# Graph layer behind a layer norm: means subtracted on ACT, all scaling on VectorE, other places for sums and rests

## The diff under test

On ACT the first two slices no longer take the square of (x + the negative mean) straight from x; ACT writes x minus mean to h_sb (Identity with a bias), then squares h_sb a slice at a time. ACT scales nothing afterwards; VectorE scales all four slices. VectorE sums the first slice of x ahead of the row pointers, and subtracts the mean of the fourth slice ahead of the first pointers. On ACT part 0 is taken ahead of the copies of counts, part 1 behind the third copy. On VectorE the rest of h moves from behind batch 1 to behind batch 0, the rest of the rest from behind batch 3 to behind batch 4. In double tile 1 TensorE does the first 20 high sums before the first counts, and waits for part 2 only at the low sums.

```diff
@@ scalar
-                for s in range(ACT_SLICES):
-                    act.wait_ge(mean_made, s + 1)
-                    for t in range(CUTS[s], CUTS[s + 1]):
-                        last = nc.scalar.activation(sq_sb[:, t, :], x_sb[:, t, :], ACT.Square, bias=mean[:, t:t + 1])
-                    last.then_inc(squared, 1)
-                for s in range(ACT_SLICES, SLICES):
+                for s in range(SLICES):
                     at = slice(CUTS[s], CUTS[s + 1])
-                    act.wait_ge(mean_sub, s - ACT_SLICES + 1)
+                    if s < ACT_SLICES:
+                        act.wait_ge(mean_made, s + 1)
+                        for t in range(CUTS[s], CUTS[s + 1]):
+                            last = nc.scalar.activation(h_sb[:, t, :], x_sb[:, t, :], ACT.Identity, bias=mean[:, t:t + 1])
+                        last.then_inc(centered, 1)
+                        act.wait_ge(centered, s + 1)
+                    else:
+                        act.wait_ge(mean_sub, s - ACT_SLICES + 1)
                     nc.scalar.activation(sq_sb[:, at, :], h_sb[:, at, :], ACT.Square).then_inc(squared, 1)
...
-                def scale():
-                    act.wait_ge(scale_made, 1)
-                    for s in range(ACT_SLICES):
-                        for t in range(CUTS[s], CUTS[s + 1]):
-                            last = nc.scalar.activation(h_sb[:, t, :], x_sb[:, t, :], ACT.Relu,
-                                                        bias=shift[:, t:t + 1], scale=rstd[:, t:t + 1])
-                        last.then_inc(h_scaled, 1)
...
                 take_codes(0)
-                scale()
+                take_part(0)
...
                         if j == 0 and u == 2:
-                            take_part(0)
-                        if j == 0 and u == 5:
                             take_part(1)
@@ vector
                     chain(nc.vector.reciprocal(rstd[:, :], std[:, :]))
-                    by_act = slice(0, CUTS[ACT_SLICES])
-                    nc.vector.tensor_tensor(shift[:, by_act], mean[:, by_act], rstd[:, by_act], ALU.mult).then_inc(scale_made, 1)
-                    for s in range(ACT_SLICES, SLICES):
+                    for s in range(SLICES):
...
                 pack_src()
+                sum_features(0)
                 take_rows()
-                for s in range(ACT_SLICES):
-                    find_mean(s).then_inc(mean_made, 1)
-                for s in range(ACT_SLICES, SLICES - 1):
+                negative_mean(0).then_inc(mean_made, 1)
+                sum_features(1)
+                negative_mean(1).then_inc(mean_made, 1)
+                for s in range(ACT_SLICES, SLICES):
                     subtract_mean(s)
+                variance(0)
                 count_below(0)
                 set_pointers(0)
-                subtract_mean(SLICES - 1)
-                for s in range(SLICES):
+                for s in range(1, SLICES):
                     variance(s)
...
-                        if j == 0 and b == 1:
+                        if j == 0 and b == 0:
                             rest_of_h()
-                        if j == 0 and b == 3:
+                        if j == 0 and b == 4:
                             rest_of_rest()
@@ tensor
-                        for u in range(3 * v, 3 * v + 3):
-                            if j < DTS and u < steps_of(j):
+                        sums_first = j == 1 and v == 0
+                        if j < DTS and not sums_first:
+                            for u in range(3 * v, min(3 * v + 3, steps_of(j))):
                                 count(j, u)
...
                                 if m == 0:
                                     pe.wait_ge(part_made, 2)
-                                    pe.wait_ge(rest_in_parts, 1)
...
                             high_sums(m, range(HIGH[v], HIGH[v + 1]))
+                            if sums_first:
+                                for u in range(3):
+                                    count(j, u)
...
                             if LOW[v] < LOW[v + 1]:
+                                if m == 0:
+                                    pe.wait_ge(rest_in_parts, 1)
                                 last = low_sums(m, range(LOW[v], LOW[v + 1]))
```

More of the change, by code:

```diff
@@ L170, in build_gnn_layer @@
         mean = sb("mean", [P, NT])
-        shift = sb("shift", [P, NT])
         var = sb("var", [P, NT])
@@ L230, in build_gnn_layer @@
         first_made, rows_found, rows_made_idx = sem("first_made"), sem("rows_found"), sem("rows_made_idx")
[L231 to L234, removed]
+        mean_made, centered, mean_sub, squared, var_made, std_made = (
+            sem("mean_made"), sem("centered"), sem("mean_sub"), sem("squared"), sem("var_made"), sem("std_made"))
+        h_made, h_out, part_made, rest_made = sem("h_made"), sem("h_out"), sem("part_made"), sem("rest_made")
         rest_in_parts = sem("rest_in_parts")
@@ L341, in _ @@
                                      dst[E - 1:E].rearrange("(p e) -> p e", e=1)).then_inc(next_in, 16)
-                        sp.wait_ge(h_made, SLICES - ACT_SLICES)
-                        sp.wait_ge(h_scaled, ACT_SLICES)
+                        sp.wait_ge(h_made, SLICES)
                         sp.dma_start(h_dram.rearrange("(t p) f -> p t f", p=P), h_sb[:, :, :]).then_inc(h_out, 16)
@@ L374, in root @@
                                          scale=1.0 / F).then_inc(std_made, 1)
-                def scale():
-                    act.wait_ge(scale_made, 1)
-                    for s in range(ACT_SLICES):
-                        for t in range(CUTS[s], CUTS[s + 1]):
-                            last = nc.scalar.activation(h_sb[:, t, :], x_sb[:, t, :], ACT.Relu,
-                                                        bias=shift[:, t:t + 1], scale=rstd[:, t:t + 1])
-                        last.then_inc(h_scaled, 1)
                 def take_part(part):
                     if part == 0:
-                        act.wait_ge(h_made, SLICES - ACT_SLICES)
-                        act.wait_ge(h_scaled, ACT_SLICES)
+                        act.wait_ge(h_made, SLICES)
                         nc.scalar.copy(h_parts[:, :, 0, :], tops(h_sb)).then_inc(part_made, 1)
@@ L555, in add_bias @@
                     tiles = slice(2 * f, 2 * f + tiles_in(f))
+                    pool.wait_ge(centered, ACT_SLICES)
                     pool.wait_ge(mean_sub, SLICES - ACT_SLICES)
-                    pool.wait_ge(h_scaled, ACT_SLICES)
                     pool.wait_ge(w_in, 80)
@@ L596, in per_node, with sum_features @@
                     return bc(ap[:, CUTS[s]:CUTS[s + 1]].rearrange("p (t o) -> p t o", o=1), [P, count, F])
-                def find_mean(s):
+                def sum_features(s):
                     at = slice(CUTS[s], CUTS[s + 1])
@@ L601, in find_mean, with negative_mean @@
                     chain(nc.vector.tensor_reduce(mean[:, at], x_sb[:, at, :], AX.X, ALU.add))
+                def negative_mean(s):
+                    at = slice(CUTS[s], CUTS[s + 1])
                     return nc.vector.tensor_scalar(mean[:, at], mean[:, at], -1.0 / F, None, ALU.mult)
@@ L605, in subtract_mean @@
                     at = slice(CUTS[s], CUTS[s + 1])
-                    chain(find_mean(s))
+                    sum_features(s)
+                    chain(negative_mean(s))
                     nc.vector.tensor_tensor(h_sb[:, at, :], x_sb[:, at, :], per_node(mean, s),
@@ L671, in rest_of_h @@
                 def rest_of_h():
-                    dve.wait_ge(h_made, SLICES - ACT_SLICES)
-                    dve.wait_ge(h_scaled, ACT_SLICES)
+                    dve.wait_ge(h_made, SLICES)
                     nc.vector.tensor_tensor(rest_sb, h_sb[:, :, :], tops(h_sb), ALU.subtract).then_inc(rest_made, 1)
```

## The computation

```python
h = jnp.maximum(_layernorm(x, axis=-1), 0.0)       # x: 6250 nodes x 64 f32
msg = h[src] + edge_feat                           # 206250 edges, sorted by dst
agg = jax.ops.segment_sum(msg, dst, num_segments=6250)
hid = jax.nn.relu(agg @ W1 + b1)                   # 64 -> 128
out = x + hid @ W2 + b2                            # 128 -> 64
```

## Where the time went without the edit

| what | value |
|---|---|
| time, median of 3 runs | 516.78 us (515.47 to 518.18) |
| the profiled execution, its own time | 518.55 us |
| its span in the trace | 516.3 us |
| busy share PE / DVE / ACT / POOL | 89% / 83% / 74% / 61% |
| chain of waits, share of the span on PE | 85% |
| lo_hot (L712, VectorE), mean of one | 1865 ns |
| hi_hot (L712, VectorE), mean of one | 856 ns |
| copy of counts (L432, ACT), mean of one | 977 ns |
| sum of a slice of x (L601, VectorE), median of one | 950 ns |
| start of the first count (L870, PE) in the timeline | 34.97 us |

### One profiled run, no edit

One profiled execution on the slowest core, in us unless ns is written; L12 is line 12 of the kernel. 1 busy time (PEld: TensorE's weight loads), 2 busy tenths in 40 slices (PEclk: granted clock), 3 DMA queues, 4 the chain that ended last, 5 costly groups with the idle time before them and its releaser, 6 DMA issues.

```text
span 516.3 us, 28262 instructions
## 1 busy us (share of the span) xinstructions
PE 459.0 (89%) x12541; PEld 405.3 (79%) x12541; DVE 431.1 (83%) x527; ACT 384.4 (74%) x525; POOL 313.9 (61%) x226
## 2 busy tenths in 40 slices
PE   1013799899999999999999999999999999999994
PEld 1002688698889889888888988988898898888883
DVE  4699989788988998998898899889889988969550
ACT  2579878587878787787778778878787887877720
POOL 5487988647576566658756665756767676215100
PEclk9999999899999999999999999999999999999998
DMA  9667038655555645655565565556556455544300
GB/s 201 191 191 224 8 98 211 170 153 151 162 144 143 176 126 143 165 148 147 133 175 139 151 162 145 141 141 174 135 149 163 137 142 156 143 139 121 97 3 10
DMA packets 142767, 73.70 MB, mean 143 GB/s; under 512 B 26780, under 2 KB 140686, under 8 KB 142518
## 3 DMA queue, kind: packets, MB, share of 16 engines
q1 hardware_dynamic: 139241, 65.32, 47.2%
q0 software_dynamic: 3168, 4.90, 3.9%
q10 hardware_dynamic: 234, 1.65, 0.9%
HBM read 66.98 MB, written 4.86 MB: 139 GB/s over the span
## 4 chain that ended last, share of the span: by engine, by line
PE 85%; DVE 4%; POOL 3%; DMA 3%; ACT 2%; issue 1%; SPq 0%; DVEq 0%
PE sum_ps L883 26%; PE sum_ps L905 21%; PE count_ps L870 17%; PE sum_ps L891 14%; POOL ell L539 3%; PE sum_ps L920 3%; PE sum_ps L927 3%; ACT h_sb L380 2%; DMA g<-in_dst,row_i 1%; PE sum_ps L855 1%; DMA dst_sb<-in_dst 1%; DVE counts L637 1%; DVE var L613 1%; DVE counts L674 1%; DMA ell<-comb_rows,ell_idx 1%
## 5 line engine op out<-in xcount | busy, mean ns | idle before, releaser
L432 ACT CAST counts<-count_ps 128x882 bf16<-128x882 f32 (+2 forms) x369 | 326.8, 977 | 52.6 <-PE count_ps L870 51.3
L712 DVE TENSOR_TENSOR lo_hot<-lo_table,codes 128x3328 bf16<-128x3328 bf16 (+3 forms) x123 | 229.4, 1865 | 43.2 <-PE count_ps L870 27.8
L539 POOL DMA_INDIRECT ell<-comb_rows,ell_idx x50 | 103.0, 2060 | 88.9 <-DVE ell_idx L684 60.4
L883 PE MATMUL sum_ps<-counts,h_parts 128*128 128x256 bf16 (+1 forms) x1225 | 145.5, 273 | 0.0
L870 PE MATMUL count_ps<-hi_hot,lo_hot 64*128 64x49 bf16 x6256 | 111.0, 184 | 21.7 <-DVE hi_hot L712 10.0
L870 PEld LDWEIGHTS count_ps<-hi_hot,lo_hot 64*128 64x128 bf16 x6256 | 96.0, 94 | 42.5 <-issue 25.1
L883 PEld LDWEIGHTS sum_ps<-counts,h_parts 128*128 128x128 bf16 x1225 | 114.4, 98 | 18.1
L519 POOL DMA_INDIRECT g<-in_dst,row_i x49 | 87.5, 1786 | 40.8 <-DVE e_hot L726 25.2
L905 PE MATMUL sum_ps<-e_hot,edges 128*64 128x24 f32 x3528 | 112.0, 217 | 0.0
L905 PEld LDWEIGHTS sum_ps<-e_hot,edges 128*64 128x64 f32 x3528 | 106.9, 138 | 2.6
L712 DVE TENSOR_TENSOR hi_hot<-hi_table,codes 128x1300 bf16<-128x1300 bf16 (+3 forms) x123 | 105.3, 856 | 0.0
(11 more groups left out here) (110 smaller groups left out, 209.0 us busy)
## 6 DMA issues: line engine op xcount, KB each, us to landing
edges<-in_edge_attr SPq DMA_DIRECT2D x294, 192.0 KB
h_rows<-h_sb SPq DMA_DIRECT2D x1, 1568.0 KB, 10.3
x_sb<-in_x SPq DMA_DIRECT2D x4, 384.0 KB, 10.1
out<-o_sb SPq DMA_DIRECT2D x24, 64.0 KB, 2.3
comb_rows<-counts ACTq DMA_DIRECT2D x1, 1443.8 KB
dst_rows<-in_dst SPq DMA_DIRECT2D x49, 18.0 KB
ell<-comb_rows,ell_idx POOLq DMA_INDIRECT x50, 4.1
g<-in_dst,row_i POOLq DMA_INDIRECT x49
```

What stands on the lines that cost most here:

```text
L432: nc.scalar.copy(counts[j % 2][:, :, 0:2 * half].rearrange("p s (h i) -> p h s i", h=2)[:, :, :, first + a:first + b], count_ps[u % 3][:, ...
L539: nc.gpsimd.indirect_dma_start(out=ell[j % 2][0:rows, h, :, :].rearrange("p s w -> p (s w)"), out_offset=None, in_=comb_dram[:, :], in_off ...
L712: return nc.vector.tensor_tensor(out_ap.rearrange("p i (a t) -> p i a t", t=2), bc(table_ap.rearrange("p (o a t) -> p o a t", o=1, t=2), [ ...
L883: nc.tensor.matmul(sum_ps[m % 2][:, 0:cols], parts[:, s, 0:2 * F], counts[m % 2][:, s, 0:cols], start=(s == 0), stop=False, skip_group_che ...
```

## Expected

TensorE's loop bounds the time from 69.59 us, its start set by VectorE's hots and a slot gather. VectorE's terms give about -0.5 us (516.3); weighed with a shorter gather (514.5 or less), a 1.3 us gain: 515.5 us, range 512.9 to 517.8.

## On the chip

About level: a run takes 0.42% more time than it did.

The changed kernel is slower: 520.03 us (median of 26 runs, 517.87 to 523.38) against 518.24 us for the kernel before (26 runs beside them, 515.47 to 520.43). The ratio is 1.0042, with a 95% interval of 1.0026 to 1.0057; 0.42% of 518.24 are 2.2 us. The profiled execution has a span of 519.3 us, against 516.3.

What follows compares the result with a forecast made beforehand.

Steps and rivals of the forecast that it cites:

- The step that failed: VectorE, first tile: the match needs its gathered slots, so normalisation starts only 0.5 to 1.0 us sooner, by estimate.
- the way to slower: VectorE's first sum of x, ahead of the row pointers, waits for its load; gathers move about 1.5 us, giving 518.3 us.
- a further chance on top: Fourth slice's load on VectorE also comes late; only then does the time go over 519.4 us.
- the statistics end some 2.8 us sooner: Ahead of the first normalisation: without ACT's 24 scalings (8.06 us), the statistics end some 2.8 us sooner.
- VectorE's own sum: VectorE's terms: -0.75 earlier start, +1.89 two slices, -0.18 shift, -1.43 wait for ACT; about -0.5 us.
- chances of more: If the slot gather shortens, VectorE's 1.57 us idle goes too: 2 us or more won, 514.5 or less.
- The early high sums: TensorE, double tile 1: high sums may start near 54 instead of 58.25, up to 4 us sooner.
- TensorE then runs into VectorE's hots and into the gather: TensorE after the early high sums: limited by VectorE's hots (2.7 us a batch) and the slot gather.
- The hope that the gather would shorten: GpSimd's slot gather of 16.11 us from 46.40: if shorter, 2 us or more won, 514.5 us or less.

## Looking back

### Why the prediction was wrong

It forecast 515.5 us from a before of 516.78, a gain of 1.3 us; the measured change is a loss of 2.2 us. Of the 4.5 us between 515.5 and the measured 520.03, 1.5 us are no fault of the change: the 516.78 us was the median of three runs, and over 26 runs the kernel before takes 518.24.

**The main cause is the fourth slice of x, moved ahead of the first pointers.** Its load landed at 22.53 us. VectorE waited 4.46 us for it and then had 3.1 us of work (sum, mean, subtraction, the first variance) before it could turn to the gathered rows of dst, which in the kernel before had landed at 22.2 and been worked on at once. The first pointers came 3.4 us late, and the gather that they start made the first match 1.97 us late. With this one move undone, and all else of the change kept, the kernel took 516.49 us, 0.9977 (0.9953 to 1.0002) of the time before; with this move (and the first variance) alone, made in the kernel before, it took 519.44 us, 1.0030 (1.0010 to 1.0050). By the ratios the move costs 3.4 us beside the rest of the change and 1.6 us alone, and the rest of the change gains 1.2 us. The landing itself varies: in the three kernels where VectorE waited for the slice it came at 22.5, 21.9 and 21.6 us, so the one profiled execution of the changed kernel shows the highest of three prices.

**The step that failed** is "the match of the first tile needs its gathered slots, so that normalisation starts only 0.5 to 1.0 us sooner". The first match was to come 0.5 to 1.0 us sooner, and came 1.97 us later. The step took the pointers that start this gather as fixed. They were not: the change put work on the fourth slice ahead of them. The trace of before could not show when this slice lands, as VectorE touched it only at 22.99, when it was there. It did show that the large loads of x took 10.1 us to land (median) and that the last issues of x were still running at 17.0 us. The prediction named a late load as the way to slower, but of the first slice, whose sum then ran at 12.29 with no wait; the fourth slice's load was named only as a further chance on top. That the statistics end some 2.8 us sooner fell with it: the root ran at 29.18 instead of 28.82. Even with the fourth slice back it ran at 27.34, 1.5 us sooner.

**VectorE's own sum was right but for that term.** It had the match 0.75 us sooner, 1.7 us for two more slices to scale, and 1.43 us back for a wait for ACT, -0.5 us in all. In the traces, for the start of double tile 2's gather, which sets the counts at 69.59: first match 1.97 us later, the longer normalisation 1.65 us (3.62 us at the first hots, less the 1.97), the vanished wait for ACT 1.43 us back. Together +2.19; the gather started 2.14 us late and the counts came 2.14 us late. With the fourth slice back in its place the terms are -1.48, +1.64 and -1.43, or -1.27, and the counts stood 1.21 us sooner than before. The -1.48 holds 0.6 us of luck, as the gathered rows landed that much sooner in this execution than in the kernel before. In another kernel with the fourth slice back, which has two small sums more on VectorE but the same order up to there, the rows landed 0.2 us later than before, the match ran at 28.81, and the sum is -0.68 + 1.64 - 1.43, the forecast's -0.5 us; its gather started 0.56 us sooner than before. That the medians with the fourth slice back lie 1.2 us below the kernel before, near the forecast gain of 1.3 us, is therefore no confirmation: the interval reaches from a gain of 2.4 us to none, and the 1.3 had been reached by weighing 0.5 us with chances of more.

**The two slices more on VectorE are no main cause, but they are not free.** Leaving them unscaled made the first hots 1.6 us sooner, beyond what an earlier load gave, and the ratio went from 1.0042 to 1.0013 with intervals that overlap, so that the effect on the time is not shown. The relief of ACT pays 1.43 of it back.

**The early high sums were sized right, and the trace shows no gain of their own.** With the fourth slice back they started at 53.46, as forecast ("near 54"), 4.8 us sooner than before. TensorE then waited for hots in double tile 1 and reached the late counts only 1.21 us sooner. So the forecast that TensorE then runs into VectorE's hots and into the gather held. No run moved these sums alone.

**The hope that the gather would shorten was not borne out.** It took 16.11, 16.11 and 16.12 us from starts of 46.40, 48.54 and 45.04, and ended each time 0.79 us behind the start of VectorE's first reduction in double tile 1. Two sums of 0.41 us that nobody reads, added on VectorE behind the last two batches of hots of double tile 0 in the kernel with the fourth slice back, cut it to 3.08 us. So here its end followed VectorE's order: it moved with VectorE's chain and gave nothing of its own.

**The clock, for which the prediction had no term,** may be a second, smaller cost. The profiled spans differ by 3.0 us where the ratio makes 2.2. In each of the traces TensorE's granted clock falls once between 56 and 100 us, and the place and length differ. The windows of the kernel after (window, its length, busy time, granted clock, DMA share, GB/s):

```profile
72.00:74.00 2.00, 2.00 (x88) 0.88 0.22 53
74.00:76.00 2.00, 2.00 (x38) 0.50 0.91 233
76.00:78.00 2.00, 2.00 (x60) 0.50 0.38 105
78.00:80.00 2.00, 2.00 (x16) 0.50 0.49 140
80.00:82.00 2.00, 2.00 (x33) 0.91 0.53 158
```

and of the kernel before:

```profile
94.00:96.00 2.00, 2.00 (x56) 0.72 0.48 119
96.00:98.00 2.00, 2.00 (x19) 0.50 0.50 115
98.00:100.00 2.00, 2.00 (x73) 0.92 1.04 288
```

0.50 is 1.2 of 2.4 GHz. In this stretch of the changed kernel matmuls took 10.05 us that take 7.04 at the full clock, a cost of 3.0 us against 1.6 in the kernel before (4.71 against 3.10). In the kernel before, the fall followed a pause of TensorE of 2.07 us, in the changed one the waits of 1.21 and 1.36 us in double tile 1.

It is not one execution's chance. The mean granted clock, taken over all executions on record, is 0.9885 with the change (28 executions) and 0.9920 without it (35, run beside the kernels of the experiments). By estimate the 0.0035 is 1.8 us of TensorE's work in 518, and at most that in time, as TensorE also waits. It is not what the fourth slice costs: with the slice back it was 0.9892, and the kernel was 3.4 us faster by the ratios; with the slice moved alone it was 0.9931, no lower than before, and the kernel was still 0.30% slower. So the lower clock came with the rest of the change and probably took away part of what that would have gained. Which part brings it was not tested.

### What to carry to other kernels

An engine's order is also an order of waits. Before work is moved ahead in it, ask when that work's data lands, not only how long the work takes: in the old place a load can look free because the engine came late to it, and the new place turns it into a wait that everything behind pays for. Idle time ahead of an operation (here VectorE's 3.42 us before the first pointers) can be filled only with work whose data is there when it begins and that ends before the idle time does. And where one chain feeds the loop's bottleneck, add the terms on that chain alone; a much earlier start elsewhere (4.8 us for the high sums) is worth what the chain gains, here 1.2 us in the best execution seen.

### What the runs showed of the hardware

A GpSimd operation issued while VectorE runs operations with two SBUF operands back to back can stand still until VectorE runs one with a single operand or pauses, however small it is itself: a gather of slots, which took 1.00 us at 24.16, took 16.11 us at 46.40, and, in the kernel with the two small sums, an operation on two elements took 10.12 us. In that kernel, with a sum of a single operand put behind the gather's start, the gather took 3.08 us and ended 0.90 us behind that sum's start. In the changed kernel with two slices left unscaled VectorE fell idle at 60.9 and the standing gather ended at 61.79; in the kernel before with the fourth slice's work moved ahead, a gather of rows stood still for 12.31 us and ended at 81.90, 0.8 us after VectorE fell idle. Not every such gather stands so long: in a kernel whose VectorE set the pointers of double tile 2 earlier, those issued at 36.83 and 39.55 between the same kinds of operations took 2.42 and 3.78 us, and what lets one in between two operations of VectorE was not found.

The Trainium skill, in "SBUF — State Buffer", section "SBUF: two separate sides", says that VectorE and GpSimd share a pair of SBUF ports under an exclusive lock, which VectorE takes for operations in a two-port mode or, against a GpSimd operation that reads SBUF, for those with two SBUF inputs. Of a DMA issued from GpSimd it says that it cannot write its descriptors while VectorE runs an operation in a two-port mode. The long rows here agree with the first: what held GpSimd up for 16.11 us were operations with two SBUF inputs, and what let it go was one with a single input, or none. The two short gathers of 2.42 and 3.78 us are not explained by it. The same page tells of a wait until VectorE's operation ends; here a gather waited over the ends of more than ten operations that followed one another, 16.11 us in all, so for such a row the measurement decides.
